# One graph layer on one core: row blocks of 128 rows instead of 112, with edge spans of 2304 instead of 2048

**Trace summary.** How to read it: one execution, slowest core, us unless ns; L and a number is a source line. 1 busy time by engine, 2 the same in 40 slices (tenths; PEclk the granted TensorE clock), 3 DMA queues, 4 the chain that set the end, 5 groups by cost and what they waited for, 6 DMA issues and landing times.

```text
span 825.6 us, 13780 instructions
## 1 busy us (share of the span) xinstructions
PE 750.3 (91%) x4434; PEld 680.5 (82%) x4434; DVE 522.4 (63%) x1148; ACT 439.9 (53%) x748; POOL 493.4 (60%) x492
## 2 busy tenths in 40 slices
PE   1668798877999999999999999999999999998995
PEld 1545576666789999999999999999999999987995
DVE  6889676577567665556665565566555666555443
ACT  2976233225666555655655555546555565555552
POOL 4105777777358777777677777776777777300000
PEclk9955899999799999999999999999999999999998
DMA  9928568548523335433433344333533333100000
GB/s 202 358 84 234 152 184 242 168 122 297 210 83 95 106 103 168 121 105 111 144 118 106 109 132 140 108 106 99 174 112 106 106 116 117 56 0 23 2 1 22
DMA packets 53565, 104.12 MB, mean 126 GB/s; under 512 B 13818, under 2 KB 36826, under 8 KB 53335
## 3 DMA queue, kind: packets, MB, share of 16 engines
q0 software_dynamic: 22624, 61.96, 25.8%
q1 hardware_dynamic: 29895, 36.20, 14.4%
q10 hardware_dynamic: 1008, 5.51, 1.8%
HBM read 87.55 MB, written 19.29 MB: 129 GB/s over the span
## 4 chain that ended last, share of the span: by engine, by line
PE 66%; POOL 13%; issue 6%; DVE 6%; DMA 4%; ACT 2%; SPq 2%; ACTq 0%; POOLq 0%; DVEq 0%
POOL G L467 12%; PE bank L1439 10%; PE bank L1600 6%; PE bank L1601 5%; PE bank L1602 5%; PE bank L1582 5%; PE bank L1583 5%; PE bank L1568 5%; PE bank L1588 5%; PE bank L1569 5%; PE bank L1570 5%; DMA G<-table_d,win 1%; DMA p_rowv<-row_in 1%; PE bank L1481 1%; PE bank L1464 1%
## 5 line engine op out<-in xcount | busy, mean ns | idle before, releaser
L467 POOL DMA_INDIRECT G<-table_d,win x448 | 471.8, 1053 | 167.5 <-issue 139.0
L677 ACT ACTIVATE t<-bank,bnbi,bnsc 128x448 f32<-128x448 f32 x224 | 155.8, 722 | 141.0 <-PE bank L1588 73.2
L1175 DVE TENSOR_TENSOR h<-t,h 128x896 fp32r<-128x896 f32 x112 | 121.8, 1092 | 164.1 <-ACT h L687 163.5
L687 ACT ACTIVATE h<-t 128x896 fp32r<-128x896 f32 x112 | 105.7, 950 | 69.0 <-PE bank L1602 68.8
L1600 PE MATMUL bank<-whi,h 128*112 128x256 f32 x448 | 127.6, 285 | 3.8 <-DVE acc L1267 3.8
L1439 PE MATMUL bank<-G,oh 128*112 128x512 f16 x448 | 116.5, 405 | 11.7 <-DMA G<-table_d,win 11.7
L1601 PE MATMUL bank<-wlo,h 128*112 128x256 f32 x448 | 126.5, 282 | 0.0
L1602 PE MATMUL bank<-whi,h 128*112 128x256 f32 x448 | 126.2, 282 | 0.0
L1439 PEld LDWEIGHTS bank<-G,oh 128*112 128x112 f16 x448 | 101.1, 283 | 15.1 <-DMA G<-table_d,win 10.8
L1568 PE MATMUL bank<-x2T,whi 128*128 128x448 f32 x224 | 89.1, 398 | 0.9 <-DVE x2T L1191 0.9
L1267 DVE SCALAR_TENSOR_TENSOR acc<-bank,wn,acc 112x256 f32<-112x256 f32 x196 | 81.0, 475 | 3.1 <-PE bank L1602 3.1
(11 more groups left out here) (240 smaller groups left out, 1271.5 us busy)
## 6 DMA issues: line engine op xcount, KB each, us to landing
G<-table_d,win POOLq DMA_INDIRECT x448
xnT_d<-xT SPq DMA_DIRECT2D x28, 224.0 KB, 2.9
xg<-xnT_d SPq DMA_DIRECT2D x7, 896.0 KB, 5.5
wraw<-wffn_in ACTq DMA_DIRECT2D x7, 768.0 KB, 8.7
x_all<-x_in SPq DMA_DIRECT2D x4, 784.0 KB, 14.1
self_d<-xn SPq DMA_DIRECT2D x4, 784.0 KB, 9.0
xc_d<-x_in SPq DMA_DIRECT2D x1, 3136.0 KB, 21.7
bs<-xc_d SPq DMA_DIRECT2D x28, 112.0 KB, 2.0
```

The lines of the kernel that those rows point to most:

```text
L467: pool.indirect_dma_start(G[:, u, s, :], None, table_d, bass.IndirectOffsetOnAxis(ap=win[:, t, u * US + s, 0:1], axis=0),).then_inc(S[f"ga ...
L677: act.activation(buf[:, c, :], banks[c][:, 0:GN], ACT.Relu, bias=bnbi[:, l, e, c:c + 1], scale=bnsc[:, l, e, c:c + 1]).then_inc(S[name + " ...
L1175: dve.tensor_tensor(hi[:, 1, :, :], buf[:, :, :], hi[:, 0, :, :].bitcast(f32), ALU.subtract)\
```

**Timings so far.**

| | before |
|---|---|
| median of three runs | 822.21 us |
| the profiled execution's own time, and its span | 827.31 us, 825.6 us |
| TensorE matmuls busy (PE) | 750.3 us, 91% |
| VectorE (DVE), ScalarE (ACT) busy | 522.4 us, 439.9 us |
| GpSimd (POOL) busy | 493.4 us, 60% |
| gathers G<-table_d on POOL | x448, 471.8 us busy, 139.0 us idle before them under "issue" |
| chain that ended last, by engine | PE 66%, POOL 13%, issue 6%, DVE 6%, DMA 4% |
| PE waited for the DMA of G at line 1439 | 11.7 us, 5 times |
| mean granted TensorE clock | 0.955 |

**Reference program.**

```python
xn = layernorm(x)
deg = segment_sum(ones, dst); dinv = rsqrt(deg)            # graph convolution
h = xn @ W.T
gnn = a * xn + (1 - a) * (segment_sum(h[src] * dinv[src] * dinv[dst], dst) + b)
k, v = layernorm of the two (rows, 8 heads, 32) parts       # linear attention
kv = einsum('nd,ne->de', k, v) / 3125                       # per head, over all rows
mix = gelu((q @ kv + xn) @ w1 + b1) @ w2 + b2 + xn
x = x + gnn + mix
y = layernorm(x); w = softmax(y @ Wr + br)                  # 8 experts, dense
for e in range(8):
    h = relu(bn1(y @ W1[e] + b1[e])); h = relu(bn2(h @ W2[e] + b2[e]))
    x = x + w[:, e] * (h @ Wo[e] + bo[e])
```

**Patch.** Tiles have 128 rows. There are 25 of them, the last with 53 rows of data, in six groups of 4 and a last group of one tile, of which 64 columns are worked on. The span of edges of a tile is 2304, 18 gathers in two units of 9. In the prologue the units stand one turn or more later, the second unit of tile 3 and both of tile 4 behind the loop. The first loads of the residual stand in four turns of the loop, the load of xg behind it, and xg shares its memory with gT, so that later loads of it wait until the last projection of a group is done. `agg_add` waits for the transpose of the tile before it, and one buffer, ag1, is gone. The last group runs the same code with fewer tiles and columns.

```diff
-P = 112
-NT = 28
+P = 128
+NT = 25
 NP = P * NT
 TG = 4
-NG = NT // TG
+NG = (NT + TG - 1) // TG
 GN = TG * P
+TAIL = 64
+NPAIR = (NT + 1) // 2
+BLK = (0, 7, 13, 19, NT)
...
-WIN = 2048
-UNIT_TURNS = {7: (0, 0), 10: (0, 1), 13: (1, 0), 16: (1, 1), 18: (2, 0), 21: (2, 1), 24: (3, 0), 27: (3, 1)}
-HOT_TURNS = {3: (0, 0), 5: (0, 1), 8: (1, 0), 11: (1, 1), 14: (2, 0), 17: (2, 1), 19: (3, 0), 22: (3, 1), 25: (4, 0)}
-EVAC_TURNS = {12: 0, 17: 1, 22: 2, 29: 3}
+WIN = 2304
+UNIT_TURNS = {8: (0, 0), 11: (0, 1), 14: (1, 0), 17: (1, 1), 20: (2, 0), 23: (2, 1), 26: (3, 0)}
+HOT_TURNS = {4: (0, 0), 6: (0, 1), 9: (1, 0), 12: (1, 1), 15: (2, 0), 18: (2, 1), 21: (3, 0), 24: (3, 1)}
+EVAC_TURNS = {13: 0, 18: 1, 24: 2}
...
-US = 8
+US = WS // 2
...
-BASE_TURN, WREST_TURN, OWN_TURN = 18, 8, 28
+BASE_TURN, WREST_TURN, OWN_TURN = 19, 8, 25
...
-        xg = sb("xg", [128, TG, 2, 2, P], f32r)
+        gT = sb("gT", [128, 2, 2, GN], f32r)
+        xg = gT[:, :, :, :].rearrange("p h c n -> p (h c n)").rearrange("p (t h c n) -> p t h c n", t=TG, h=2, c=2)
...
+        def final(q):
+            return isinstance(q, int) and q == NG - 1
+        def tiles(q):
+            return 1 if final(q) else TG
+        def cols(q):
+            return TAIL if final(q) else GN
...
+            sp.wait_ge(S["tb_ready"], NPAIR)
...
                 if t == BASE_TURN:
-                    load_first()
+                    sp.wait_ge(S["xc_out"], 16)
+                    sp.wait_ge(S["own_out"], 64)
+                    sp.wait_ge(S["bo_lo"], 1)
+                    sp.wait_ge(S["fb_over"], 1)
+                if BASE_TURN <= t < BASE_TURN + TG:
+                    load_first(t - BASE_TURN)
+            for k in range(XT):
+                sp.wait_ge(S[f"xT_out{k}"], 16)
+            load_xg(0)
...
-            sp.wait_ge(S["g_ps"], 2)
+            sp.wait_ge(S["mp_ps"], TG)
...
             def agg_add(q, t):
-                after(dve, "ag_ready", q * TG + t)
-                agg_sum(q * TG + t, ag1[:, :])
-                agg_own(q, t, ag1[:, :])
+                after_transpose(q, t)
+                agg_sum(q * TG + t, ag2[:, :])
+                agg_own(q, t, ag2[:, :])
...
-            agg(TG, 0)
             agg_transpose(0, 0)
+            agg(TG - 1, 1)
...
             mlp(0)
             project_agg(2)
             agg_transpose(0, 3)
-            agg(TG, 1)
+            agg(TG, 0)
             project_agg(3)
             for t in range(TG):
                 project_mlp(t)
+            agg(TG, 1)
...
             def group(g, prepare, ahead):
                 q, last = g + 1, int(not prepare)
+                n = tiles(q) if prepare else 0
                 if prepare:
                     agg_transpose(q, 0)
+                if n > 1:
                     agg(q * TG + 1, 0)
+                if prepare:
                     mlp(q)
...
                 for e in range(1, EXP - 1):
-                    if prepare and e < 6:
+                    if n > 1 and e < 6:
                         agg(q * TG + (e + 2) // 2, e % 2)
...
-            with pe.Fori(0, NG - 2) as g:
+            with pe.Fori(0, NG - 3) as g:
                 group(g, True, True)
+            group(NG - 3, True, True)
             group(NG - 2, True, False)
             group(NG - 1, False, False)
```

More of the change, by code:

```diff
@@ L287, in alone, with x_at, w_at, y_base @@
             return isinstance(q, int) and q == 0
+        def final(q):
[4 more added lines that the diff above has]
+            return TAIL if final(q) else GN
+        def x_at(q, t):
+            return 0 if final(q) else X_AT[t]
+        def w_at(q):
+            return 1 if final(q) else W_AT
+        def y_base(g, e):
+            return g * (EXP * TG) + e * tiles(g)
+        def y_bank(g, e, t):
+            return YP[e % 2 * 2][0:TAIL, :] if final(g) else YP[t]
         def mt_of(q, t):
@@ L356, in load_xg, with load_first @@
             def load_xg(q):
+                n = tiles(q)
                 settle(sp)
[L359 to L373, removed]
+                sp.dma_start(xg[:, 0:n, :, :, :].rearrange("p t h c n -> p t (h c n)").bitcast(f32),
+                             xnT_d[ds(q * TG, n), :, :].rearrange("t p n -> p t n")).then_inc(S["xg_in"], 16)
+            def load_first(t):
+                for i, part in ((0, xc_d), (1, self_d)):
+                    sp.dma_start(base_of(0, t, i), part[t * P:t * P + P, :]).then_inc(S[f"bs_in{t}"], 16)
             for t in range(NT):
@@ L381, in _, with next_base @@
                 if t == BASE_TURN:
-                    load_first()
+                    sp.wait_ge(S["xc_out"], 16)
[7 more added lines that the diff above has]
+            load_xg(0)
             sp.sem_inc(S["out_sent"], 1)
[L386 to L390, removed]
+            def next_base(q, t):
+                sp.wait_ge(S["bs_used"], q * TG + (t + 1))
+                load_base(q * TG + (t + 2), t % 2)
             for t in range(2):
@@ L404, in store @@
                 settle(sp)
-                sp.dma_start(ov[ds(g, 1)].rearrange("g p t d -> p (g t) d"), acc[:, :, :]).then_inc(S["out_sent"], 16)
-            with sp.Fori(0, NG - 2) as g:
-                sp.wait_ge(S["g_ps"], g * 2 + 4)
+                sp.dma_start(ov[:, ds(g * TG, TG), :], acc[:, :, :]).then_inc(S["out_sent"], 16)
+            with sp.Fori(0, NG - 3) as g:
+                for t in range(TG - 1):
+                    next_base(g + 1, t)
+                sp.wait_ge(S["mp_ps"], g * 8 + 12)
                 load_xg(g + 2)
-                group_loads(g + 1, TG)
+                next_base(g + 1, TG - 1)
                 store(g)
-            group_loads(NG - 1, 2)
+            for t in range(TG - 1):
+                next_base(NG - 2, t)
+            sp.wait_ge(S["mp_ps"], (NG - 2) * 8 + 4)
+            load_xg(NG - 1)
+            store(NG - 3)
             store(NG - 2)
-            store(NG - 1)
+            sp.wait_ge(S["y_used"], y_base(NG - 1, EXP))
+            settle(sp)
+            sp.dma_start(out_d[(NT - 1) * P:(NT - 1) * P + TAIL, :], acc[0:TAIL, 0, :]).then_inc(S["out_sent"], 16)
             after(sp, "out_sent", NG * 16)
@@ L477, in tile_gathers @@
                     gather_unit(t, u)
-            for n_pair in range(NT // 2):
+            for n_pair in range(NPAIR):
+                m = min(2, NT - 2 * n_pair)
                 pool.wait_ge(S["tb_ready"], n_pair + 1)
-                pool.dma_start(table_d[n_pair * (2 * P):(n_pair + 1) * (2 * P), :].rearrange("(m p) d -> p m d", p=P),
-                               pair_buf(n_pair).rearrange("p m h d -> p m (h d)")).then_inc(S["tb_out"], 16)
-            pool.wait_ge(S["tb_out"], 16 * (NT // 2))
+                pool.dma_start(table_d[n_pair * (2 * P):n_pair * (2 * P) + m * P, :].rearrange("(m p) d -> p m d", p=P),
+                               pair_buf(n_pair)[:, 0:m, :, :].rearrange("p m h d -> p m (h d)")).then_inc(S["tb_out"], 16)
+            pool.wait_ge(S["tb_out"], 16 * NPAIR)
             for t in range(2):
@@ L524, in normalize @@
                 act.wait_ge(S["ln_ready"], i + 1)
-                with act.Fori(7 * i, 7 * i + 7) as t:
+                with act.Fori(BLK[i], BLK[i + 1]) as t:
                     act.activation(xn[:, ds(t, 1), :], x_all[:, ds(t, 1), :], ACT.Identity,
@@ L532, in row_sums @@
                 act.wait_ge(S[f"x_in{i}"], 16)
-                for t in range(7 * i, 7 * i + 7):
-                    after(act, "ln_sum", t - 14)
+                for t in range(BLK[i], BLK[i + 1]):
+                    after(act, "ln_sum", t - BLK[2])
                     act.activation(T["sq"][:, 0:D], x_all[:, t, :], ACT.Copy, accum_out=T["sums"][:, t, 0:1])\
@@ L540, in row_squares @@
                 act.wait_ge(S["ln_mean"], i - 1)
-                for t in range(7 * i, 7 * i + 7):
-                    act.wait_ge(S["ln_square"], t - 14) if t > 14 else act.wait_ge(S["ln_sum"], 14)
+                for t in range(BLK[i], BLK[i + 1]):
+                    act.wait_ge(S["ln_square"], t - BLK[2]) if t > BLK[2] else act.wait_ge(S["ln_sum"], NT - BLK[2])
                     act.activation(T["sq"][:, 0:D], x_all[:, t, :], ACT.Square, bias=T["nmean"][:, t:t + 1],
@@ L592, in table_high @@
                 buf = pair_buf(n)
-                for m in range(2):
+                for m in range(min(2, NT - 2 * n)):
                     t = n * 2 + m
@@ L598, in _ @@
             act.wait_ge(S["dinv_sb"], 1)
-            for pair in range(NT // 2):
+            for pair in range(NPAIR):
                 table_high(pair)
@@ L681, in expert_high @@
                 name, buf, hi = (("l1", t1, h1), ("l2", t2, h2))[l]
-                m = g * EXP + e
+                m, n = g * EXP + e, cols(g)
                 after(act, name + "_act", m * 2 + 2)
                 if l:
-                    after(act, "y_ps", m * TG)
-                act.activation(hi[:, 0, :, :], buf[:, :, :], ACT.Copy).then_inc(S[name + "_hi"], 1)
+                    after(act, "y_ps", y_base(g, e))
```

(126 more changed lines are left out.)

137 lines of the change are left out of this document (72 added, 65 removed).

**Estimate beforehand.** TensorE and GpSimd both nearly full, with GpSimd's gathers binding: they end near 702 us, then 15, 72, about 29 and 3 us make 821 us of span, 4.5 us less than before. Forecast 817.5 us, range 808 to 828.

**Outcome.** The edit cost 1.3% of the run time.

The changed kernel takes 834.16 us, the median of four runs (832.61 to 837.88), where the kernel before took 823.2 us beside it. The ratio is 1.013, with a 95% interval of 1.0094 to 1.0166: slower by 1.3%. The profiled execution has a span of 831.4 us, 5.8 us more than the 825.6 us of before.

What follows compares the result with a forecast made beforehand.

Steps and rivals of the forecast that it cites:

- about 29 us for the last tile, where eight experts wait on short chains between engines: Last group, one tile: about 29 us, spent with eight experts waiting on short chains between engines.
- The sum: Whole kernel: gathers end near 702 us, then 15, 72, about 29 and 3 us, giving 821 us of span.
- The gathers don't let it: Main part: all 50 units must be added up before the fifth of six full groups ends, so gathers set the time.
- TensorE alone would end some 20 us earlier: Main part: without the limit of the gathers, TensorE would end some 20 us earlier.
- 360 of them left at 210 us: First unit of tile 4 added up: 360 gathers left at 210 us, where before 360 were left at 218.2 us.
- the last near 702 us: End of the gathers: 360 at 1.36 us take 490 us, ending near 702 us, 10 us earlier.
- forecast 98: A full group on GpSimd: 72 gathers, 98 us.
- forecast 96: A full group on TensorE: about 96 us, estimated from columns.
- followed by 119 us: Stretch behind the gathers: 15 us of the fifth group, 72 of the sixth, about 29 of the last tile, 3 of store.
- the last group but one: Sixth full group, behind the gathers: 72 us, from 201 matmuls taking 33.5 us, a tenth more for 512 columns, and its start.
- 21 us for 15: Between the end of the gathers and the sixth group: 15 us of the fifth group left.
- The strongest way to the other side: First main group waits longer for its gathers and the last tile costs 38 us instead of 29: 830 us.

**Why the prediction was wrong.**

**The main cause.** The change leaves a last group of one tile, and its 64-column matmuls run with TensorE at its lower clock, 1.2 GHz. In the trace the granted clock is 0.50 from 784 to 829 us, a matmul costs 0.21 us instead of 0.11, and the group takes 47.8 us. With TensorE moving 256 columns there instead of 64, and nothing else changed, the clock stayed at 1.00, the group took 29.4 us, and the kernel 815.0 us instead of 834.2: 1.3% quicker than the kernel before instead of 1.3% slower. These 19 us turn the sign.

**The step that failed: "about 29 us for the last tile, where eight experts wait on short chains between engines".** The term measured 47.8 us. The reason I gave was wrong too: there are hardly any waits on chains, since PE is busy for 43.54 of the last 45 us. The prediction says nothing of the clock, so the group was priced at the upper one without a reason. With 256 columns and the upper clock the group takes 29.4 us, and that this is my 29 is luck: it is TensorE's own time for 240 matmuls of 0.12 us, not waits on chains. The sum reached 821 us of span and the span was 831.4; the time was off by more, 817.7 for 834.16, because I took 3.4 us off the profiled span to come to the median, as in the kernel before (825.6 and 822.21), and after the change the median lies 2.8 us above it. In the kernel before, the last stretch had 448 columns and a clock of 1.00 (755 to 790 us), and I carried that over to matmuls of another width.

**What the profile showed and what it hid.** Narrow matmuls gain little even at the upper clock: 64 columns cost 0.11 us and 256 cost 0.12. Each matmul loads its own weights of 128 columns, and with 256 columns TensorE's weight loads (PEld) are busy for 15.00 of 15 us, so the loads are the likely bound. The Trainium skill, "TensorE: Matmul & The Clock Gate", section "LDWEIGHTS (loading the stationary operand)", gives the load as columns divided by 1.2, in ns, which is 107 ns for 128 columns; the 0.11 us of this trace at the upper clock agree, the 0.21 us at the lower one are twice that. The fall in the last group could not be read from the kernel before, because nothing in its main part moves so few columns for long. But that a busy TensorE can be at the lower clock could be read: in its prologue it worked for 10 us without a gap at 0.50, on matmuls of 512 columns, 0.42 us from start to start (a stretch as above, then two starts):

```profile
60.00:70.00 10.00, 10.00 (x21) 5.73 (x22) 10.00 (x27) 10.00 (x26) 7.42 (x11) 0.50 0.72 197
```

```profile
68.56 0.63 PE L1419 MATMUL bank<-wkv,xT 128*112 128x512 f32 x1
68.98 0.63 PE L1417 MATMUL bank<-wkv,xT 128*112 128x512 f32 x1
```

**"The gathers don't let it": right as a mechanism, mis-sized by 20 us.** I had said that TensorE alone would end some 20 us earlier and that the gathers hold it back. So I let the sum go along the gathers, with 360 of them left at 210 us, when TensorE would free a half of the gathers' buffer by adding up the first gathers of tile 4, and the last near 702 us. Those matmuls started at 184.7 us already, GpSimd's waits for TensorE fell from 21.4 us to 1.8, and the last gather started at 682.5 us. The pace was as I had it: a full group took 97.4 us, forecast 98, and with one gather in nine left out it took 95.7, TensorE's own pace, forecast 96. That the gathers bind the kernel after was shown: with 400 of them instead of 450 it took 810.6 us, 23.5 us less, of which the trace has 11.2 us ahead of the first group and 8.9 us in the six full groups, and GpSimd waited 47.5 us for TensorE. What was wrong is the conclusion that an end of the gathers would be followed by 119 us: it was followed by 149, of which 19 are the clock, 5 the last group but one (77.3 us for 72; some 2 of them are the clock too, which stood at 0.50 from 775 to 780 us: with 512 columns in the last group it didn't fall there, and this group took 75.0), and the rest lies between the last gather and the start of that group (21 us for 15). So two errors of 20 and 30 us stood against each other, and the sum was off by 10.

**"The strongest way to the other side".** I named as the risk that the first main group waits longer for its gathers and the last tile costs 38 us, together 830 us. The first half went the other way: the first group started at 214.2 us, 6.5 us earlier than before. The last tile was the right place with the wrong cause and half the size (9 us more than the 29, where 19 came). And my range ended at 828 us, short of this very case.

**Where the expected gain went.** Three tiles less of layer 3 and projections, three turns less of the prologue and a last group of one tile instead of four pay when taken together: with the clock up at the end the kernel is 8.8 us quicker than before (815.0 for 823.8 us beside it); what each of them is worth was not measured. More stays out of reach while the gathers are as many, 450 for 448: GpSimd works on them from 71.7 to 682.5 us and waits only 1.8 us for TensorE in that time.

**What to carry to other kernels.**

When a change leaves a small remainder block, don't price it by its share of rows, and don't price it at the clock of the full blocks: look at the granted clock in the stretches where the matmuls get narrow. Where it falls although TensorE is busy, try the same instructions with more columns, whose results nobody reads; here 256 columns instead of 64 were 19 us quicker, while 512 gained nothing (834.3 us) and 128 did in half of the runs only. And where two engines are full at once, ask which one the change relieves: TensorE has 244 matmuls less, the gathers are as many as before.

**What the runs showed of the hardware.**

- TensorE's clock fell to 1.2 GHz inside a stream of narrow matmuls, 2.8 us behind the last wait, and stayed there: 64 columns in the changed kernel (granted clock 0.50 over 45 us with PE busy for 43.5), also in the kernel with fewer gathers (0.50 from 785 to 809 us). In the same group with 256 and with 512 columns it was at 1.00. The Trainium skill, "TensorE: Matmul & The Clock Gate", section "Why this matters for your kernels", gives idle gaps between bursts of matmuls as what drops the clock. Gaps alone don't explain these runs: the wait of 1.24 us at the group's start stands in the runs with 256 and 512 columns too, and with 64 columns the clock stayed down while PE was busy for 43.54 of 45 us. That the wait had a part in the fall is not excluded.
- Neither the busy share nor the width alone tells the clock. In the kernel before it was 0.50 from 60 to 70 us, with PE busy for 10.00 of 10 us on matmuls of 512 columns. And in the run with 256 columns in the last group, matmuls of 256 columns at the end of the group before ran at 0.50 from 780 to 782 us, behind a wait of 1.60 us.
- With 128 columns the same program took either 813 to 814 us or 833 to 837 us, three runs each. A single run of such a kernel says little.
- What a matmul costs with 128 weight columns of four bytes, from start to start: 0.11 us for 64 columns, 0.12 for 256, 0.205 for 448 and 0.23 for 512 at the upper clock, and 0.21 for 64 and for 128 at the lower one.
